# A decoder block on one core: the orders of all engines set anew, the maxima of the scores split in two steps, later loads issued behind the tiles of probabilities times values

## The chip, the core and the metric

The kernel runs on one core of a Trainium2 chip. The core has a matrix engine (TensorE, PE in the profile, with its weight loads as PEld), VectorE (DVE), ScalarE (ACT), GpSimd (POOL) and a queue that issues transfers (SyncE, SP). Each engine works through its own list of instructions in order; they meet through semaphores. The metric is the device time of one execution in microseconds; the median of the runs is compared.

## The reference

Eight sequences of 128 tokens with 128 features go through three steps, each followed by adding the input and a layer norm: self-attention of 16 heads with relative positions, cross-attention over 77 context rows of the same batch, and a mixture of 16 experts of which each token uses the best two, beside a shared expert.

```python
content_score = jnp.einsum('bthd,bshd->bhts', q + u_bias, k)
pos_score = _rel_shift(jnp.einsum('bthd,phd->bhtp', q + v_bias, p))
attn = jax.nn.softmax((content_score + pos_score) / math.sqrt(dh), axis=-1)
ctx = jnp.einsum('bhts,bshd->bthd', attn, v).reshape(b, t, d)
...
topk_p, topk_i = jax.lax.top_k(probs, K)          # router, K = 2 of 16
y = jax.nn.silu(xf @ wg) * (xf @ wu) @ wd          # each expert
return (acc + y * c[:, None], None)
```

## The kernel before

**The start.** x is normed (stats on VectorE, power on GpSimd, xh), transposed (xT0 to xT3), and projected to queries and keys. Each is split into a high and a low half-precision part, and "jobs" copy them by matmul into the layout that the scores need. "fill" and "warm" steps are matmuls whose result nobody reads.

**Scores.** They are computed in 16 units of 128 x 1024 values in PSUM, three units at a time (SLOTS). For unit u: TensorE does scores(u) (48 matmuls). VectorE takes the maxima over keys in 32 x 32 blocks (L763), brings the four partitions' groups together (L766), merges them (L774) and splits the result in two parts (L776). TensorE subtracts it by 16 matmuls, shift(u). ScalarE takes the exponential twice (L594 in full precision, L598 in half precision), and GpSimd subtracts the one from the other (L465), so that the probabilities are a high and a low part, ph and pl. The queries of two units at a time (a pair) are copied by four transfers (L377) into one of three slots.

**Probabilities times values, "pv".** Units 0 to 7 make the first half of the tokens, 8 to 15 the second. pv0 to pv3 are the four tiles of the first half, pv4 to pv7 those of the second; each is 64 matmuls of 17 columns, and needs all units of its half. VectorE reads a tile out (L783, L784), GpSimd multiplies by the reciprocal (L500), then come transposes (ctxT), the output projection with residual (attn), the norm, the transposes of it (norm), cross-attention (cross, probs, mix) and the norm of that, whose transposes (next) feed the router (lg, router, pick) and the experts. The quarters 0 and 1 of the tokens (the first half) go through this while units 12 to 15 are still under way; quarters 2 and 3 go through it between the first experts.

**Experts.** There are two groups of 512 tokens, 9 steps each. gate_up(k) is six matmuls of 512 columns; ScalarE takes the tanh, VectorE makes two products (hidden, L818 and L831), GpSimd multiplies by the routing weights (L476), and down(k) adds four tiles to PSUM. The routing weights of a group go cw, transposed by TensorE (cwT), to DRAM and back, spread over partitions (L393, L400). The last three steps' downs are the "ends".

**What sets the order.** For each engine a table of step names is written out by hand or by a planner: PE_STEPS, ACT_STEPS, DVE_STEPS, POOL_STEPS (lines 257 to 290). A loop on each engine walks its table; a step waits only for the semaphores that it needs, and everything behind it on that engine waits with it. Transfers are issued on SP in program order: the pairs' query copies, with the context's two loads (ct, cn) between pairs 6 and 7, then the tie row, and the down weights (wd) once GpSimd has done unit 15. wd lies in the same memory as the full-precision exponentials (moe_c), ct in that of the keys' split (kp_c). On GpSimd, residual() adds the output bias to x in one instruction (L453).

## Time and profile before

| | |
|---|---|
| median of 3 runs | 161.84 us (161.84 to 166.42) |
| the profiled execution's own time | 162.31 us |
| its span on the core | 160.5 us |
| TensorE busy | 138.9 us (87%) |
| VectorE busy | 114.0 us (71%) |
| ScalarE busy | 84.8 us (53%) |
| GpSimd busy | 91.7 us (57%) |
| transfers | 10.86 MB, mean 68 GB/s |

Times in rows are microseconds from the start of the span. A busy TensorE is not TensorE at its peak: its matmuls are pipelined and their ends are modelled. The idle time in front of an instruction stands in brackets with what ended it; "issue" there is time in which the engine waited for nothing that the profile shows.

### The profile page before, as it was taken

Reading aid. Unit: us, or ns where it says so; the run is one execution under the profiler, and the core shown is the slowest. Engines: PE = TensorE matmul, PEld = TensorE weight load, DVE = VectorE, ACT = ScalarE, POOL = GpSimd, SP = SyncE. Lnnn points to the kernel's source line nnn. Section 1 sums busy time; section 2 is a strip of 40 time slices with the busy share of each in tenths; the row PEclk is TensorE's granted clock in tenths of the full one; section 3 lists DMA queues with packets and bytes.
Section 4 is the critical chain, followed back from the end, with each engine's and each line's share of the span. In section 5 each row is a group of like instructions: output and inputs, shape, how many; then the busy total and the mean of one; then the engine's idle time right before and its main releaser. Section 6 shows DMA issues by size and latency. Waiting matters only on the chain.

```text
span 160.5 us, 5140 instructions
## 1 busy us (share of the span) xinstructions
PE 138.9 (87%) x2080; PEld 107.8 (67%) x2080; DVE 114.0 (71%) x346; ACT 84.8 (53%) x159; POOL 91.7 (57%) x108
## 2 busy tenths in 40 slices
PE   6879899889979976959899579997999999999950
PEld 2344367577779876959555469685787998878840
DVE  6846629899999957295976512787578859968652
ACT  3787555978898820567686411334645612342302
POOL 8939900558996791572777723013745860279842
PEclk9999999999999999699999975599999999999998
DMA  4560143200231560000000400003761000265401
GB/s 152 166 273 0 44 90 79 59 4 2 54 85 26 149 130 11 4 4 6 2 0 0 141 14 4 0 0 86 208 200 43 0 4 0 83 206 185 127 0 65
DMA packets 8138, 10.86 MB, mean 68 GB/s; under 512 B 1579, under 2 KB 5267, under 8 KB 7987
## 3 DMA queue, kind: packets, MB, share of 16 engines
q1 hardware_dynamic: 7539, 10.02, 21.5%
q10 hardware_dynamic: 576, 0.53, 1.0%
q8 instruction: 16, 0.26, 0.7%
q14 instruction: 7, 0.06, 0.1%
HBM read 7.85 MB, written 0.59 MB: 53 GB/s over the span
## 4 chain that ended last, share of the span: by engine, by line
PE 57%; DVE 16%; ACT 8%; issue 7%; DMA 6%; POOL 3%; SPq 1%; ACTq 1%; DVEq 0%
PE ps L919 53%; DVE pm L763 5%; PE ps L1043 3%; DMA pe_sb<-in_pos_emb 3%; DVE nmf L774 2%; ACT moe_c L594 2%; DMA pl<-cw_d 2%; DVE pm L766 2%; ACT ph L598 2%; DVE nmf L776 1%; POOL pl L465 1%; SPq L400 1%; DMA cw_d<-cwT 1%; DVE st L685 1%; DVE q_c L727 1%
## 5 line engine op out<-in xcount | busy, mean ns | idle before, releaser
L465 POOL TENSOR_TENSOR pl<-moe_c,ph 128x512 f16<-128x512 f32 x32 | 36.2, 1156 | 19.3 <-ACT ph L598 19.3
L919 PEld LDWEIGHTS ps<-qd,kp 128*128 128x128 f16 x768 | 25.3, 100 | 2.6 <-issue 1.4
L919 PE MATMUL ps<-qd,kp 128*128 128x32 f16 (+1 forms) x768 | 26.2, 196 | 0.9 <-issue 0.8
L763 DVE TRANSPOSE_TENSOR_REDUCE pm<-ps 128x32 f32<-128x1024 f32 x16 | 19.9, 1246 | 8.1 <-PE ps L919 7.8
L416 POOL TENSOR_TENSOR rstd<-ve,half 128x2 f32<-128x2 f32 x16 | 11.1, 694 | 24.8 <-DVE ve L690 24.7
L476 POOL TENSOR_TENSOR ph<-ph,pl 128x512 f32<-128x512 f32 x16 | 20.3, 1280 | 7.9 <-DMA pl<-cw_d 5.4
L594 ACT ACTIVATE moe_c<-ps 128x1024 f32<-128x1024 f32 x16 | 16.5, 1032 | 12.2 <-PE ps L919 11.5
L919 PE MATMUL ps<-moe_c,ph 128*128 128x128 f32 x144 | 19.0, 279 | 1.1 <-POOL ph L476 1.0
L919 PEld LDWEIGHTS ps<-moe_c,ph 128*128 128x128 f32 x144 | 17.4, 191 | 2.6 <-issue 1.3
L659 ACT ACTIVATE ph<-ps 128x512 f32<-128x512 f32 x18 | 10.6, 595 | 14.1 <-PE ps L919 14.1
L919 PE MATMUL ps<-i_warm 128*128 128x512 bf16 x55 | 16.3, 436 | 1.5 <-DVE i_warm L666 1.5
L598 ACT ACTIVATE ph<-ps 128x1024 f16<-128x1024 f32 x16 | 16.5, 1031 | 0.0
L919 PE MATMUL ps<-x2l,wfh 128*128 128x512 f32 x36 | 15.8, 438 | 0.8 <-DVE ph L818 0.8
L919 PE MATMUL ps<-x2h,wfh 128*128 128x512 f32 x36 | 14.6, 407 | 0.0
L919 PE MATMUL ps<-x2h,wfl 128*128 128x512 f32 x36 | 14.5, 404 | 0.0
L818 DVE SCALAR_TENSOR_TENSOR ph<-ph,ps 128x512 f32<-128x512 f32 x18 | 12.3, 682 | 2.1 <-ACT ph L659 2.1
L831 DVE SCALAR_TENSOR_TENSOR ph<-ph,ps 128x512 f32<-128x512 f32 x18 | 12.4, 686 | 1.8 <-POOL ph L476 1.2
L919 PE MATMUL ps<-i,nmf 128*128 128x64 bf16 x256 | 10.5, 196 | 3.5 <-DVE nmf L776 3.4
L919 PEld LDWEIGHTS ps<-i,nmf 128*128 128x128 bf16 x256 | 9.3, 100 | 6.0 <-issue 4.8
L919 PE MATMUL ps<-vp,pl 128*64 128x17 f16 x256 | 10.3, 183 | 2.3 <-issue 2.3
L919 PE MATMUL ps<-vp,ph 128*64 128x17 f16 x256 | 10.5, 184 | 1.9 <-issue 1.5
L919 PEld LDWEIGHTS ps<-vp,ph 128*64 128x64 f16 x256 | 9.8, 123 | 3.1 <-issue 3.0
(129 smaller groups left out, 254.9 us busy)
## 6 DMA issues: line engine op xcount, KB each, us to landing
pl<-cw_d SPq DMA_DIRECT2D x32, 128.0 KB, 3.0
qd<-q_dn SPq DMA_DIRECT2D x32, 64.0 KB, 2.1
ph<-in_w_ffn SPq DMA_DIRECT2D x1, 1152.0 KB, 5.0
moe_c<-in_w_down SPq DMA_DIRECT2D x1, 576.0 KB, 5.2
x_sb<-in_x SPq DMA_DIRECT2D x2, 256.0 KB, 3.2
out<-pl SPq DMA_DIRECT2D x4, 128.0 KB, 1.8
wp<-in_w_proj ACTq DMA_DIRECT2D x1, 320.0 KB, 5.0
kp_c<-in_ctx_t SPq DMA_DIRECT2D x1, 308.0 KB
```

Source lines behind the costliest of these rows:

```text
L416: nc.gpsimd.tensor_tensor(rstd[:, q * QN:(q + 1) * QN], ve[:, q * QN:(q + 1) * QN], half[:, q * QN:(q + 1) * QN], ALU.pow).then_inc(rstd_r ...
L465: last = nc.gpsimd.tensor_tensor(lo, p32[:, u % 2, k * 512:(k + 1) * 512].rearrange("p (n i) -> p n i", i=CI), hi, ALU.subtract)
L476: nc.gpsimd.tensor_tensor(hh[:, k % 3, :], gu[:, k % 3, :], cwr[:, n % CW_SLOTS, :], ALU.mult).then_inc(hid_ready, 1)
L594: nc.scalar.activation(p32[:, u % 2, :].rearrange("p (k n) -> p k n", k=2), unit(u), ACT.Exp, scale=SC).then_inc(p_f32, 1)
L598: nc.scalar.activation(ph[:, ih, heads, :, i0:i0 + CI].rearrange("p h b i -> p (h b) i"), unit(u).rearrange("p k (n i) -> p (k n) i", i=CI ...
L659: nc.scalar.activation(th[:, n % 3, :], ps[:, n % 2, :], ACT.Tanh, scale=0.5).then_inc(th_ready, 1)
L763: link(nc.vector.tensor_reduce(pm[:, m, 0, :], unit(u).rearrange("p k (n c) -> p (k n) c", c=BLK), AX, ALU.max, apply_transpose=True))
L766: last = nc.vector.tensor_reduce(pm[0:BLK, m, q, :], pm[BLK * q:BLK * (q + 1), m, 0, :].rearrange("p (n o) -> p n o", o=1), AX, ALU.max)
L818: nc.vector.scalar_tensor_tensor(out=ga[:, m, :], in0=th[:, m, :], scalar=1.0, in1=ps[:, k % 2, :], op0=ALU.add, op1=ALU.mult).then_inc(ga ...
L831: nc.vector.scalar_tensor_tensor(out=dst[:, m, :], in0=ga[:, m, :], scalar=0.5, in1=ps[:, 2 + k % 2, :], op0=ALU.mult, op1=ALU.mult).then_ ...
L919: return nc.tensor.matmul(o, w, r, start=start, stop=stop, skip_group_check=True)
L1043: last = nc.tensor.transpose(ps[0:parts, mid(q), j * T:(j + 1) * T], src(q * QN + j), ident[:, :])
```

## The change

All four tables get another order. On VectorE the function maxima(u) is split: scores(u) takes the maxima in blocks and sends a new semaphore, peaks; merge(u) waits for it and does the rest. On SP the context's loads and the tie row stand behind all query copies and wait for four pv tiles; the down weights wait for eight pv tiles instead of for unit 15 on GpSimd. Tie row and down weights get a semaphore each (tie_in, wd_in) in place of a common one, so that the picks wait for the first alone and down for the second alone. The matmuls of the fill and warm steps go from 43 to 33 in all; every other instruction stays.

```diff
+HALF_TILES = 4
...
-            table0 xT0 fill2 xT1 query0 xT2 fill3 fill2 job0 fill2 xT3 key0 key1 job1 job2 job3 job4 job5 job6
...
+            table0 xT0 xT1 fill4 query0 xT2 xT3 job0 key0 fill1 key1 job1 job2 job3 job4 job5 job6 job7 job8
...
-                if pair == UH // 2 + PAIR_SLOTS - 1:
-                    sp.wait_ge(scores, UH)
-                    sp.dma_start(ct, ctx_t.rearrange("p (b s) -> p b s", b=B)).then_inc(ctx_in, 16)
-                    sp.dma_start(cn[0:S], ctx_n.rearrange("b s d -> s b d")).then_inc(ctx_in, 16)
-            sp.dma_start(tie, tie_d.partition_broadcast(P)).then_inc(moe_in, 16)
-            sp.wait_ge(p_lo, UNITS)
-            sp.dma_start(wd, w_down.rearrange("p (n c) -> p n c", c=D)).then_inc(moe_in, 16)
+            sp.wait_ge(pv_ps, HALF_TILES)
+            sp.dma_start(ct, ctx_t.rearrange("p (b s) -> p b s", b=B)).then_inc(ctx_in, 16)
+            sp.dma_start(cn[0:S], ctx_n.rearrange("b s d -> s b d")).then_inc(ctx_in, 16)
+            sp.dma_start(tie, tie_d.partition_broadcast(P)).then_inc(tie_in, 16)
+            sp.wait_ge(pv_ps, 2 * HALF_TILES)
+            sp.dma_start(wd, w_down.rearrange("p (n c) -> p n c", c=D)).then_inc(wd_in, 16)
...
-                link(nc.vector.tensor_reduce(pm[:, m, 0, :], unit(u).rearrange("p k (n c) -> p (k n) c", c=BLK), AX,
-                                             ALU.max, apply_transpose=True))
+                nc.vector.tensor_reduce(pm[:, m, 0, :], unit(u).rearrange("p k (n c) -> p (k n) c", c=BLK), AX,
+                                        ALU.max, apply_transpose=True).then_inc(peaks, 1)
+
+            def merge(u):
+
+                m = u % 2
+                dve.wait_ge(peaks, u + 1)
```

In the tables the pieces that matter most read, on VectorE, before "scores10 pv0 pv1 pv2 scores11 pv3 scores12 scores13 attn0 attn1 scores14 cross0 scores15" and now "scores10 pv0 merge10 scores11 pv1 pv2 merge11 scores12 pv3 merge12 scores13 merge13 scores14 attn0 attn1 merge14 cross0 scores15 merge15".

On TensorE, behind the third pv tile: `i,nmf` is a shift, `qd,kp` are scores, `vp,ph` and `vp,pl` are pv, `ident,xh` is ctxT. Before:

```order
L919 MATMUL ps<-vp,pl 64x17 x2
L919 MATMUL ps<-i,nmf 128x64 x16
L1043 MATMUL ps<-ident,xh 128x128 x2
L919 MATMUL ps<-qd,kp 128x4x16 x8
L919 MATMUL ps<-qd,kp 128x32 x16
L919 MATMUL ps<-qd,kp 128x4x16 x8
L919 MATMUL ps<-qd,kp 128x32 x16
L919 MATMUL ps<-i,nmf 128x64 x16
```

And now:

```order
L927 MATMUL ps<-vp,pl 64x17 x2
L927 MATMUL ps<-i,nmf 128x64 x16
L927 MATMUL ps<-qd,kp 128x4x16 x8
L927 MATMUL ps<-qd,kp 128x32 x16
L927 MATMUL ps<-qd,kp 128x4x16 x8
L927 MATMUL ps<-qd,kp 128x32 x16
L927 MATMUL ps<-i,nmf 128x64 x16
L927 MATMUL ps<-vp,ph 64x17 x2
```

Before, the last pv row is that of pv3, and the shift behind it is shift10, then ctxT0, scores12 and shift11. Now the pv row ahead of shift10 is that of pv2, and pv3 begins behind shift11.

On GpSimd, around the residual addition (`x_sb`): `pl` is a half of a unit's subtraction (two for each unit), `xh` the product of a pv tile, `rstd` and `off` a norm's power. Before:

```order
L465 TENSOR_TENSOR pl<-moe_c,ph 128x32x16 x6
L453 TENSOR_TENSOR x_sb<-x_sb,rw 128x1024
L465 TENSOR_TENSOR pl<-moe_c,ph 128x32x16 x14
L500 TENSOR_TENSOR xh<-xh,rec 128x128 x4
L465 TENSOR_TENSOR pl<-moe_c,ph 128x32x16 x4
L416 TENSOR_TENSOR rstd<-ve,half 128x2
```

And now:

```order
L466 TENSOR_TENSOR pl<-moe_c,ph 128x32x16 x18
L454 TENSOR_TENSOR x_sb<-x_sb,rw 128x1024
L501 TENSOR_TENSOR xh<-xh,rec 128x128
L466 TENSOR_TENSOR pl<-moe_c,ph 128x32x16 x2
L501 TENSOR_TENSOR xh<-xh,rec 128x128
L466 TENSOR_TENSOR pl<-moe_c,ph 128x32x16 x2
```

The residual moves from behind unit 2's subtraction to behind unit 8's, and each pv tile's product now stands between two units' subtractions.

On TensorE, between pv7 and the first gate_up: `wr,xnT` are lg0 and lg1, `i_warm` a warm step, `ident,xh` ctxT2, `x2l,wfh` the first matmul of gate_up0. Before:

```order
L919 MATMUL ps<-vp,pl 64x17 x2
L919 MATMUL ps<-wr,xnT 128x16 x4
L919 MATMUL ps<-i_warm 128x512 x3
L1043 MATMUL ps<-ident,xh 128x128 x2
L919 MATMUL ps<-x2l,wfh 128x512
```

And now, first what stands ahead of pv7 and then what stands behind it:

```order
L1051 MATMUL ps<-ident,x 128x128 x2
L927 MATMUL ps<-wr,xnT 128x16 x4
L927 MATMUL ps<-vp,ph 64x17 x2
L927 MATMUL ps<-vp,pl 64x17 x2
```

```order
L927 MATMUL ps<-vp,ph 64x17 x2
L927 MATMUL ps<-vp,pl 64x17 x2
L1051 MATMUL ps<-ident,xh 128x128 x2
L927 MATMUL ps<-x2l,wfh 128x512
L927 MATMUL ps<-x2h,wfl 128x512
```

lg0 and lg1 move ahead of pv7, and the three warm matmuls are gone.

## Rows read from the trace of the kernel before

**Rows 1.** The page: busy time, share and instructions; queues (packets, MB, share)
```profile
PE 138.9 (87%) x2080; PEld 107.8 (67%) x2080; DVE 114.0 (71%) x346; ACT 84.8 (53%) x159; POOL 91.7 (57%) x108
...
q8 instruction: 16, 0.26, 0.7%
```
**Rows 2.** Timeline of VectorE (start, us, engine, line, operation, out<-in), units 5, 6, 8
```profile
41.52 0.88 DVE L776 TENSOR_TENSOR nmf<-nmf 64x16 f32<-64x16 f32 x1
...
44.85 0.89 DVE L776 TENSOR_TENSOR nmf<-nmf 64x16 f32<-64x16 f32 x1
...
48.40 1.25 DVE L763 TRANSPOSE_TENSOR_REDUCE pm<-ps 128x32 f32<-128x1024 f32 x1
...
50.82 0.17 DVE L776 TENSOR_TENSOR nmf<-nmf 64x16 f32<-64x16 f32 x1
```
**Rows 3.** Timeline of GpSimd at the residual addition
```profile
38.89 2.36 POOL L453 TENSOR_TENSOR x_sb<-x_sb,rw 128x1024 f32<-128x1024 f32 x1
41.21 6.73 POOL L465 TENSOR_TENSOR pl<-moe_c,ph 128x512 f16<-128x512 f32 x6
```
**Rows 4.** Busy time by stretch: length, engines' busy us, clock granted, DMA, GB/s
```profile
57.70:83.30 25.60, 21.12 (x496) 17.94 (x493) 18.03 (x57) 12.98 (x22) 14.46 (x18) 0.93 0.05 13
94.20:104.40 10.20, 10.20 (x150) 8.33 (x150) 4.58 (x22) 2.52 (x7) 2.59 (x5) 0.50 0.02 3
```
**Rows 5.** Timeline of VectorE, units 10, 12 and 15
```profile
54.92 1.24 DVE L763 TRANSPOSE_TENSOR_REDUCE pm<-ps 128x32 f32<-128x1024 f32 x1
...
57.33 0.31 DVE L776 TENSOR_TENSOR nmf<-nmf 64x16 f32<-64x16 f32 x1
...
67.43 1.25 DVE L763 TRANSPOSE_TENSOR_REDUCE pm<-ps 128x32 f32<-128x1024 f32 x1 [2.92 <-PE ps L919]
...
83.05 0.17 DVE L776 TENSOR_TENSOR nmf<-nmf 64x16 f32<-64x16 f32 x1
```
**Rows 6.** Timeline of TensorE, pv0 to shift10
```profile
55.06 0.20 PE L919 MATMUL ps<-vp,ph 128*64 128x17 f16 x2
...
59.12 0.64 PE L919 MATMUL ps<-qd,kp 128*128 128x32 f16 x16 [0.82 <-issue]
...
63.12 0.20 PE L919 MATMUL ps<-vp,ph 128*64 128x17 f16 x2 [1.48 <-issue]
...
63.48 1.03 PE L919 MATMUL ps<-i,nmf 128*128 128x64 bf16 x16
```
**Rows 7.** Timeline of TensorE, scores12 and scores13
```profile
64.78 2.54 PE L919 MATMUL ps<-qd,kp 128*128 128x64 f16 x48
...
67.87 1.56 PE L919 MATMUL ps<-qd,kp 128*128 128x64 f16 x48
```
**Rows 8.** Timeline of TensorE, pv4 to gate_up0
```profile
89.26 0.20 PE L919 MATMUL ps<-vp,ph 128*64 128x17 f16 x2 [0.44 <-POOL pl L465]
...
93.38 0.20 PE L919 MATMUL ps<-vp,pl 128*64 128x17 f16 x2 [2.27 <-issue]
...
100.17 1.44 PE L919 MATMUL ps<-i_warm 128*128 128x512 bf16 x3
...
101.69 0.78 PE L919 MATMUL ps<-x2l,wfh 128*128 128x512 f32 x1
```
**Rows 9.** Transfers from 88 to 99 us: GB/s in 40 slices; the load's landing
```profile
GB/s 0 0 0 0 0 0 0 177 117 117 268 385 385 436 134 84 0 34 17 34 17 0 0 60 0 0 0 0 0 0 0 0 0 0 0 0 0 60 0 0
...
moe_c<-in_w_down SPq DMA_DIRECT2D x1, 576.0 KB, 5.2
```
**Rows 10.** Timeline of TensorE at the start
```profile
9.34 1.10 PE L919 MATMUL ps<-xnT,wp 128*128 128x512 f32 x2 [0.81 <-ACT xnT L549]
...
10.49 1.24 PE L919 MATMUL ps<-i_warm 128*128 128x512 bf16 x5
```
**Rows 11.** Timeline of GpSimd, unit 15's subtraction and y1's power
```profile
86.84 2.27 POOL L465 TENSOR_TENSOR pl<-moe_c,ph 128x512 f16<-128x512 f32 x2 [1.15 <-ACT ph L598]
...
147.86 0.69 POOL L416 TENSOR_TENSOR rstd<-ve,half 128x2 f32<-128x2 f32 x1
```

More of the change, by code:

```diff
@@ L263, in decoder_block @@
-            shift13 attn1 scores15 norm0 warm2 warm4 norm1 cross0 warm4 shift14 warm5 cross1 probs0 warm5
-            shift15 mix0 probs1 warm2 warm6 mix1 warm1 warm2 pv4 pv5 next0 pv6 next1 pv7 lg0 lg1 warm3 ctxT2
-            gate_up0 ctxT3 attn2 gate_up1 cwT0 gate_up2 attn3 down0 norm2 gate_up3 gate_up4 norm3 cross2
-            gate_up5 cross3 probs2 down1 mix2 down2 probs3 down3 gate_up6 mix3 next2 gate_up7 gate_up8 lg2 down4
-            next3 down5 lg3 down6 down7 gate_up9 down8 gate_up10 cwT1 down9 gate_up11 gate_up12 gate_up13
@@ new lines, in decoder_block @@
+            pv0 scores11 pv1 pv2 shift10 scores12 shift11 pv3 ctxT0 scores13 shift12 scores14 ctxT1 attn0
+            shift13 attn1 scores15 warm4 norm0 warm4 cross0 norm1 shift14 cross1 warm2 warm4 probs0 warm2
+            shift15 mix0 warm8 probs1 warm2 mix1 warm1 pv4 pv5 next0 warm1 pv6 next1 lg0 lg1 pv7 ctxT2 gate_up0
+            ctxT3 gate_up1 attn2 cwT0 gate_up2 attn3 gate_up3 norm2 down0 cross2 gate_up4 norm3 gate_up5 probs2
+            cross3 down1 mix2 probs3 gate_up6 down2 mix3 down3 next2 gate_up7 down4 gate_up8 next3 down5 lg2 lg3
@@ L285, in decoder_block @@
[L285 to L290 removed]
+            job21 shift4 job22 job23 shift5 job24 shift6 value0 job25 shift7 value1 shift8 shift9 shift10
@@ new lines, in decoder_block @@
+            shift11 ctxT0 shift12 ctxT1 shift13 attn0 norm0 attn1 norm1 cross0 shift14 probs0 cross1 shift15
+            probs1 mix0 mix1 next0 next1 router0 ctxT2 gate_up0 ctxT3 cwT0 gate_up1 attn2 gate_up2 norm2
+            gate_up3 attn3 cross2 gate_up4 norm3 gate_up5 probs2 cross3 probs3 gate_up6 mix2 next2 gate_up7 mix3
+            gate_up8 next3 router1 gate_up9 gate_up10 cwT1 gate_up11 gate_up12 gate_up13 gate_up14 gate_up15 y0
+            gate_up16 gate_up17 y1 y2""")
+        DVE_STEPS = steps("""
+            stats0 stats1 stats2 xh1 stats3 xh3 table0 qbias0 query0 key0 job1 job3 key1 job5 job7 scores0
+            merge0 scores1 merge1 scores2 merge2 query1 vbias1 scores3 merge3 scores4 merge4 scores5 merge5
+            scores6 merge6 scores7 merge7 scores8 merge8 scores9 value0 merge9 value1 scores10 pv0 merge10
+            scores11 pv1 pv2 merge11 scores12 pv3 merge12 scores13 merge13 scores14 attn0 attn1 merge14 cross0
+            scores15 merge15 cross1 mix0 mix1 pv4 pv5 pv6 router0 pv7 pick0 hidden0 attn2 hidden1 attn3 hidden2
+            cross2 hidden3 hidden4 cross3 hidden5 mix2 hidden6 mix3 hidden7 hidden8 router1 pick1 hidden9
+            hidden10 y0 hidden11 hidden12 hidden13 hidden14 hidden15 y1 hidden16 hidden17 y2 y3 out3""")
@@ new lines, in decoder_block @@
+        POOL_STEPS = steps("""
+            zero1 power0 power1 power2 power3 consts0 wffn0 shift0 shift1 shift2 shift3 shift4 shift5 shift6
+            shift7 shift8 residual0 pv0 shift9 pv1 shift10 pv2 shift11 pv3 shift12 attn0 attn1 shift13 shift14
+            shift15 mix0 mix1 pv4 rest0 rest1 pv5 pv6 pv7 attn2 attn3 hidden1 hidden2 hidden3 hidden4 mix2
+            hidden5 hidden6 mix3 hidden7 rest2 rest3 hidden8 hidden10 y0 hidden11 hidden12 hidden13 hidden14
+            hidden15 y1 hidden16 hidden17 y2 y3""")
@@ L834, in _ @@
             for stage, n in DVE_STEPS:
-                if stage == "stats":
+                if stage == "merge":
+                    merge(n)
+                elif stage == "stats":
                     dve.wait_ge(x_in[n // 2], 16)
```

37 lines of the change are left out of this document (10 added, 27 removed).

## The prediction

> **What bounds the kernel now.** I read the page first, then the busy time by stage, then the timelines of VectorE, TensorE and GpSimd around the waits. No engine bounds the whole span: TensorE is busy 87% [rows 1], but its limit changes by stage.
>
> Up to 57.7 us VectorE is the limit. A unit of scores costs it the maximum of 1.25 us and three small steps, 2.6 us from the start of unit 8's maximum to the end of its last step (48.40 to 50.99) [rows 2]. The last step, the subtraction of L776, takes 0.17 us there and 0.88 and 0.89 us in units 5 and 6 [rows 2]. It then ends where an instruction of GpSimd ends: GpSimd had done the residual addition at 38.89 to 41.25 and caught up with six subtractions in a row, 1.12 us each, whose borders lie at 42.3 and 45.7 [rows 3], and the two long steps end at 42.40 and 45.74.
>
> From 57.7 to 83.3 us VectorE is busy only 18.03 of 25.60 us [rows 4]: it waits for TensorE, the longest time 2.92 us before unit 12's maximum at 67.43 [rows 5]. TensorE stands still inside runs of instructions that wait for no engine, which the profile calls issue: 0.82 us within scores11 and 1.48 us within pv3 [rows 6]. (pv is a tile of probabilities times values; scores, shift, pv, ctxT, next, lg and gate_up are the names of the order tables.) From 59.12 to 63.12 lie 16 + 112 matmuls, each with its weight load: 256 instructions. The page has 16 transfers of instructions with 0.26 MB in all, about 16 KB each, for a TensorE with 2080 matmuls and as many loads [rows 1]. I read it so: a transfer brings 256 instructions, and a new one can be had about every 4.0 us. A pv tile spends its 128 instructions in 1.0 us (two tiles from 55.06 to 57.08 [rows 6]), so two tiles in a row run the store empty.
>
> The consequence is bad because of the order. shift10, whose maxima were finished at 57.64, stands behind pv2 and pv3 and starts at 63.48 [rows 6]. And TensorE then runs at half its clock, 1.2 of 2.4 GHz, for a while: scores12 takes 2.54 us where scores13 takes 1.56 [rows 7]. Unit 15's last step ends at 83.22 [rows 5].
>
> The same happens again at pv4: 2.27 us of issue at 93.38 [rows 8], while the load of the down weights is moving at 268 to 436 GB/s [rows 9], and then a granted clock of 0.50 from 94.2 to 104.4 with TensorE busy all 10.2 us [rows 4]. After that TensorE is nearly full, and the last part ends on GpSimd's products.
>
> The trace's own time is 162.31 us, a span of 160.5 and 1.8 around it; the median of the runs shown is 161.84, 0.3% lower. The sum is made against 162.31.
>
> **The change part by part.**
>
> *Maxima and merge as two steps.* In 11 of 16 units merge stands right behind its maximum, the same instructions with the same wait. In the others a value, pv or attn step moves between the two, so the total on VectorE stays. Cost nothing by itself; it lets pv0 to pv2 be read out, and their banks be freed, while TensorE works on.
>
> *The start.* Five warm-up matmuls stand between xT2 and job0, two more before xT3 [rows 10], at 0.22 us each 1.5 us on TensorE's path to the keys. In the change four stand before query0, where TensorE waits 0.8 us anyway [rows 10], and one before key1. ScalarE does xT2 before query0's split, which makes that split 0.6 us later. The keys gain, the queries lose: I take 0.5 us gained (0 to 0.8).
>
> *The residual addition* goes behind unit 8's subtraction on GpSimd. The two blocked steps cost 0.71 + 0.72 us over the clean one; but GpSimd still works 2.27 us per unit of 2.6, so some steps will meet it again. I take 0.5 gained (0 to 1.4). Where it goes now, it can block unit 10's L776 by up to 2.36 us [rows 3]; the code gap in pv1 hides that. Without that gap it would cost about 1.5.
>
> *Units 10 to 15*, the main term. I carry durations of the rows through the new order, everything 1.0 us earlier from the two points above. TensorE does pv0 (54.1 to 55.1), scores11 (to 56.5) and most of pv1 until the code runs out at 57.3. It goes on at about 58.3, as 3.5 to 4.0 us lie between two supplies (59.12 is the supply before 63.12, and 128 matmuls ahead of 59.12 is the middle of pv0, at 55.6); pv2 ends at 59.5, and shift10 starts there, 4.0 earlier than 63.48. scores12 meets the next gap (supply at 62.3) and ends 62.7; shift11, pv3 and ctxT0 follow to 64.4; scores13 ends at 66.9 after the gap at 66.3; shift12, scores14, ctxT1, attn0 to 69.8; shift13, attn1, scores15 to 72.7. VectorE: merge13 ends 69.5, maximum 14 at 70.8, two statistics of 1.0 us 72.7, merge14 74.4 (with 0.4 of blocking), cross0 at 75.3 behind the norm on ScalarE, unit 15 done at 77.9. Against 83.22 that is 5.3, of which 1.0 is counted above: **4.3 gained**. Bounds: none gained, if gaps and waits eat it; at best VectorE never waits from maximum 10 on. Before, 54.92 to 83.22 are 28.3 us [rows 5]; its work in it is six units of 2.6, four pv outputs of 0.45 and two statistics, 19.5, so 8.8 gained at most. The remaining way to pv4 (exponentials and GpSimd's subtraction of 2.27, ending 89.11 before [rows 11]) is the same length.
>
> *pv4 to the first gate_up.* Before, 89.26 to 101.69 [rows 8]. The three warm matmuls ahead of ctxT2, 1.2 us at half clock [rows 8], go; one comes before pv6, 0.4. lg0 and lg1 stand ahead of pv7, which starts the router earlier, but VectorE reads pv7 out before pick0, so the picks, and gate_up2 behind them, still come after pv7: I take nothing for it. The load of the down weights now waits for the eighth pv tile. It overlapped the 2.27 us gap, which was 0.8 longer than the 1.48 us one; I take 0.6 of that back (0 to 1.45). Together **1.4 gained** (0.8 to 2.2).
>
> The Trainium skill (Runtime: NRT & Kernel Launch, section Instruction fetch mechanics) says the cost of crossing a 16 KiB block of instructions is mostly hidden. This trace disagrees: gaps of 1.48 and 2.27 us. By that page the move of the load would give 0 instead of 0.6, and the sum would be 156.7 instead of 156.1.
>
> *The loads themselves.* The down weights take 5.2 us to land [rows 9]; issued at pv7's end, about 94, they are there by 99.5. down0 stands behind gate_up3 now, about 103. That margin of 3 to 4 us is the cover; without it TensorE would wait behind down0 in order. The context loads are issued behind pv3 at 64 and are needed by cross0 near 75. They stood between the query copies of pairs 6 and 7 on the SP queue; the copies of pair 7 now go earlier. The tie row is far from its use. Cost nothing.
>
> *The expert part.* The same matmuls, which fill TensorE. One step is worse: y0's power, 0.9 us on GpSimd (0.69 for the first of its two steps, as y1's [rows 11]), stood ahead of hidden10, when GpSimd waited; now it is behind hidden10, where its products set the end. Less 0.4 of waits for transfers there: 0.5 lost (0 to 0.9).
>
> **Sum:** -0.5 - 0.5 - 4.3 - 1.4 + 0.5 = -6.2; 162.31 - 6.2 = **156.1 us**.
>
> **Rivals.**
>
> *The clock stays full behind pv4*, as it did behind pv0 and pv1. Then the 10.2 us at half speed come back in part: TensorE's work in them would take 5.1 less; I take two thirds, 3.5, as gate_up2 also waits for the picks that VectorE makes behind pv7. 152.6. For it: pv7 now ends a shorter stretch, and gate_up comes sooner. Against: pv4 to pv7 are still nearly side by side with a gap in them.
>
> *The gain is lost before pv4.* The new stretch has three code gaps where there were two, and VectorE takes cross0 and attn1 in order ahead of units 15 and 14, so a late ScalarE or GpSimd holds the maxima. If each of units 12 to 15 comes 0.8 later than in my walk, 3.2 of the 4.3 go: 159.3, no change that can be told.
>
> *Slower: the clock falls at pv1's gap and stays half up to pv4.* The work of TensorE from shift10 to scores15 is 14.2 us at full clock; by scores12 against scores13 (2.37 to 1.40 us between starts [rows 7]) it becomes 24, while the 3.1 us of gaps vanish: 7.1 lost. The 27 warm-ups there, 0.22 us each, cost 5.9 more. 156.1 + 13 = 169. It decides if the granted clock is under 0.6 over 58 to 80. For it: half clock followed a 1.48 us gap, and the change takes ten warm-up matmuls away in all. Against: there scores13 was at full clock again, after scores12 had run without a gap.
>
> **How the numbers follow.** Forecast 0.48, full clock 0.22, gain lost 0.20, slow clock 0.05, the rest 0.05 spread evenly. Forecast alone: 154 to 158.3. With the bounds of the terms and the two near rivals the range is 151.0 to 160.5, which leaves out the slow clock and the ends of the others. About 2% is what a measurement of this kernel can tell from no change. Faster by over 2% is below 158.6: forecast, full clock and a part of the lost gain, 0.76. Within 2%: most of the lost gain, 0.18. Slower: 0.06.
>
> **What would show it.** Right: shift10 starts before 61 and no longer behind pv3; unit 15's last step ends near 78; pv4 starts near 84; no issue gap over 2 us inside pv5; the first gate_up near 94. The residual on GpSimd at 55 to 59, and VectorE's L776 short in units 4 to 9. The forecast is wrong if gaps called issue sum to over 5 us between 54 and 73, if cross0 is read later than 77 or if TensorE waits at down0 for the weights.

## The result, and the profile after

| | before | changed |
|---|---|---|
| median of the runs shown | 161.84 us | 152.07 us (149.31 to 153.81) |
| the profiled execution: time, span | 162.31, 160.5 us | 153.81, 152.0 us |
| TensorE busy | 138.9 us (87%) | 135.6 us (89%) |
| VectorE busy | 114.0 us (71%) | 114.4 us (75%) |
| GpSimd busy | 91.7 us (57%) | 91.7 us (60%) |

The ratio of the runs is 0.9285, with a 95% interval of 0.9161 to 0.9409: some 7% less, where 156.1 us (3.8% less) was forecast. It compares the faster executions of each kernel alone, and those of the changed one (149.31 and 150.91, 150.1 on average) lie just under the range of 151.0 to 160.5, which holds the median of all four. Executions of the changed program differ among themselves by up to 5 us, and a good part of what follows is about why; the profile of the changed kernel below is of the slowest of the four.

The page after: busy time, the granted clock in 40 slices, the transfers of instructions.

```profile
PE 135.6 (89%) x2067; PEld 106.2 (70%) x2070; DVE 114.4 (75%) x346; ACT 84.6 (56%) x159; POOL 91.7 (60%) x108
...
PEclk9999999999999999999999655599999999999996
...
q8 instruction: 16, 0.26, 0.7%
```

The timeline of VectorE after, units 5, 6, 9, 10 and 15 (it answers to [rows 2, 5]; L782 is the old L776), and GpSimd's residual addition ([rows 3]):

```profile
40.38 0.17 DVE L782 TENSOR_TENSOR nmf<-nmf 64x16 f32<-64x16 f32 x1
...
43.06 0.17 DVE L782 TENSOR_TENSOR nmf<-nmf 64x16 f32<-64x16 f32 x1
...
51.80 0.17 DVE L782 TENSOR_TENSOR nmf<-nmf 64x16 f32<-64x16 f32 x1
...
55.69 1.18 DVE L782 TENSOR_TENSOR nmf<-nmf 64x16 f32<-64x16 f32 x1
...
77.00 0.17 DVE L782 TENSOR_TENSOR nmf<-nmf 64x16 f32<-64x16 f32 x1
```
```profile
54.49 2.35 POOL L454 TENSOR_TENSOR x_sb<-x_sb,rw 128x1024 f32<-128x1024 f32 x1
```

As foreseen, the long L782 steps of units 5 and 6 are short, and the residual, which ends at 56.84, now holds up unit 10's (1.18 us, to 56.87). Unit 9 is done at 51.97 (before 54.28), unit 15 at 77.17 (forecast 77.9, before 83.22).

The timeline of TensorE after: shift10 with the next two stops for instructions ([rows 6]), then pv4, the stop in pv5, gate_up0 ([rows 8]) and gate_up2:

```profile
57.51 0.64 PE L927 MATMUL ps<-i,nmf 128*128 128x64 bf16 x16
...
59.58 0.55 PE L927 MATMUL ps<-qd,kp 128*128 128x32 f16 x13 [0.41 <-issue]
...
64.06 0.64 PE L927 MATMUL ps<-qd,kp 128*128 128x32 f16 x16 [0.51 <-issue]
...
82.73 0.20 PE L927 MATMUL ps<-vp,ph 128*64 128x17 f16 x2 [0.31 <-POOL pl L466]
...
86.00 0.23 PE L927 MATMUL ps<-vp,pl 128*64 128x17 f16 x2 [1.29 <-issue]
...
93.95 0.78 PE L927 MATMUL ps<-x2l,wfh 128*128 128x512 f32 x1
...
99.94 0.48 PE L927 MATMUL ps<-x2l,wfh 128*128 128x512 f32 x1
```

Busy time by stretch after ([rows 4]): length, busy us and instructions of PE, PEld, DVE, ACT, POOL, then the granted clock (1.00 is 2.4 GHz, 0.50 is 1.2), DMA share, GB/s.

```profile
57.70:77.30 19.60, 17.13 (x391) 14.25 (x390) 16.90 (x55) 12.74 (x22) 13.68 (x17) 1.00 0.14 38
...
84.90:98.60 13.70, 12.08 (x168) 10.64 (x169) 6.17 (x28) 3.77 (x10) 3.06 (x7) 0.50 0.14 45
```

shift10 starts 6.0 earlier, no longer behind pv3, and the clock is full up to pv4. Behind pv4 TensorE again stops in pv5 and again runs at half its clock, for 13.7 us (10.2 before). The stop begins at 84.7 and the clock is down from 84.9, so most of the stop lies behind the fall of the clock. The load of the down weights moves later: the page's line on it has 3.8 us to landing (5.2 before), and no matmul of down waits for it.

By stage, from the profiled executions. The second column of "changed" is another execution of the same kernel (e1 below), in which TensorE didn't stop in pv5. gate_up2's start before and in e1:

```profile
106.84 0.47 PE L919 MATMUL ps<-x2l,wfh 128*128 128x512 f32 x1
```
```profile
95.43 0.48 PE L927 MATMUL ps<-x2l,wfh 128*128 128x512 f32 x1
```

| stretch | before | changed | changed, e1 | forecast of the difference |
|---|---|---|---|---|
| start to pv4 | 89.26 | 82.73 | 83.05 | -5.3 |
| pv4 to gate_up2's start | 17.58 | 17.21 | 12.38 | -1.4 (up to gate_up0) |
| gate_up2's start to the end | 53.7 | 52.1 | 52.1 | +0.5 |
| span | 160.5 | 152.0 | 147.6 | -6.2 |

### The profile page after: what moved, and what is told of

Read it like the earlier page. It is cut to its first block, busy times and chain, and to the rows that moved or that the text cites. A ratio compares the mean times of both kernels' runs of the same rounds, so it can differ in the third digit from the quotient of the medians.

```text
span 152.0 us, 5117 instructions
## 1 busy us (share of the span) xinstructions
PE 135.6 (89%) x2067; PEld 106.2 (70%) x2070; DVE 114.4 (75%) x346; ACT 84.6 (56%) x159; POOL 91.7 (60%) x108
## 4 chain that ended last, share of the span: by engine, by line
PE 56%; DVE 18%; issue 7%; ACT 6%; DMA 5%; POOL 5%; SPq 0%; DVEq 0%; POOLq 0%
PE ps L927 52%; DVE pm L764 5%; PE ps L1051 3%; DMA x_sb<-in_x 2%; DVE nmf L780 2%; DVE st L686 2%; DMA pl<-cw_d 2%; DVE pm L772 2%; POOL ph L477 2%; POOL pl L466 1%; POOL rstd L417 1%; ACT ph L599 1%; ACT moe_c L595 1%; DVE mv L689 1%; DVE xh L698 1%
## 5 line engine op out<-in xcount | busy, mean ns | idle before, releaser
L927 PEld LDWEIGHTS ps<-qd,kp 128*128 128x128 f16 x768 | 24.1, 98 | 3.2 <-issue 2.0
L927 PE MATMUL ps<-qd,kp 128*128 128x32 f16 (+1 forms) x768 | 25.4, 193 | 1.0 <-issue 0.9
L927 PEld LDWEIGHTS ps<-moe_c,ph 128*128 128x128 f32 x144 | 17.6, 191 | 2.8 <-issue 1.2
L927 PE MATMUL ps<-x2l,wfh 128*128 128x512 f32 x36 | 16.4, 456 | 0.0
L927 PE MATMUL ps<-x2h,wfl 128*128 128x512 f32 x36 | 14.8, 412 | 0.0
L927 PE MATMUL ps<-i_warm 128*128 128x512 bf16 x42 | 13.2, 448 | 1.6 <-DVE i_warm L667 1.5
L837 DVE SCALAR_TENSOR_TENSOR ph<-ph,ps 128x512 f32<-128x512 f32 x18 | 12.4, 687 | 2.5 <-POOL ph L477 1.9
L927 PEld LDWEIGHTS ps<-vp,pl 128*64 128x64 f16 x256 | 10.1, 125 | 1.4 <-issue 1.4
```

The source lines that it names most:

```text
L837: nc.vector.scalar_tensor_tensor(out=dst[:, m, :], in0=ga[:, m, :], scalar=0.5, in1=ps[:, 2 + k % 2, :], op0=ALU.mult, op1=ALU.mult).then_ ...
L927: return nc.tensor.matmul(o, w, r, start=start, stop=stop, skip_group_check=True)
```

## The experiments

Each kernel is the changed one with the edit shown; six executions of each. Kernels that ran beside each other on one chip: e1 to e4, e5 to e8, e9 to e12, e13 to e16, e17 with e18.

### The changed kernel twice more (e1, e17)

> The changed kernel, unaltered, for its spread and as the measure for the three others. Theory A (the stretch at half clock behind pv4 varies from execution to execution and its length is what makes 149.3 or 153.8 us of one program): the profiled execution shows full clock up to pv4, half clock for some length behind it, and the span follows that length, 152.0 us where it is 13.65 us and about 147.5 where the mean clock is 0.995, so about 0.33 us of span for each us at half clock. Theory B (the spread has another source, such as loads): the span does not follow that length; an execution of about 148 us can have 10 us or more at half clock.

> The changed kernel, unaltered, beside the next run on the same chip. Theory A (the pause in pv5 comes in some executions and not in others): times from 149 to 155 us, median 151 to 153. Theory B (the earlier spread was one of chips or jobs): all executions within 1.5 us.

e1: 149.36 to 154.69, median 151.44. e17: 149.56 to 154.70, median 153.73. So the spread belongs to the program and not to a chip (theory A of e17, whose median lies above A's 153). The kernel before, run beside e17, spreads as widely: 158.88 to 164.86. The times of the two profiles differ in one stretch. TensorE in e1, pv4, gate_up0, then the stretch from pv4 to gate_up2; below it the same stretch of e17, in which TensorE stopped in pv5 for 1.85 us:

```profile
83.05 0.20 PE L927 MATMUL ps<-vp,ph 128*64 128x17 f16 x2 [0.31 <-POOL pl L466]
...
89.98 0.51 PE L927 MATMUL ps<-x2l,wfh 128*128 128x512 f32 x1
...
83.00:95.40 12.40, 11.88 (x292) 10.36 (x293) 8.45 (x39) 4.54 (x12) 4.59 (x10) 0.86 0.15 50
```
```profile
82.80:100.60 17.80, 15.41 (x293) 13.68 (x294) 8.47 (x38) 4.65 (x12) 4.55 (x10) 0.62 0.11 36
```

The same work takes 12.4 us at a clock of 0.86 and 17.8 us at 0.62. Before and behind this stretch the two agree within 0.3 us. Theory A holds for the place, but its factor of 0.33 us of span for each us at half clock is too small for these two, since the stop in pv5 comes on top.

The transfers of instructions tell the two kinds apart. These rows show what the queues moved from 72 to 88 us, in 40 slices of 0.4 us, in e1 and then in e17; all of it is instructions:

```profile
GB/s 0 0 0 0 0 0 0 0 0 0 0 0 0 0 0 0 0 0 0 41 0 0 0 0 0 0 0 0 0 0 0 0 0 41 0 0 0 0 0 0
```
```profile
GB/s 0 0 0 0 0 0 0 0 0 0 0 0 0 0 0 0 0 0 0 0 0 0 0 0 0 0 0 0 0 0 41 0 0 0 0 0 0 0 0 41
```

In e1 a transfer starts at 79.8, 3.3 us ahead of pv4; in e17 it starts at 84.3, 1.4 us behind pv4's start, and the stop ends behind it. All the profiles fall into these two kinds. In eight (before, changed, e2, e4, e5, e8, e11, e17) the transfer starts 0.9 to 1.9 us behind pv4's start, and seven of them stop in pv5 for 1.3 to 2.5 us; the eighth, e11, has warm-ups there. In the other twelve it starts 2.7 to 6.4 us ahead of pv4, and none stops in pv5 for 0.5 us or more.

### What moved pv4 by 6.5 us (e2, e3, e9)

```diff
 e2: GpSimd's order
- shift2 shift3 ... shift8 residual0 pv0 shift9
+ shift2 residual0 shift3 ... shift8 pv0 shift9
 e3: all engines' orders from unit 10 to pv4 as before (TensorE's shown)
- pv0 scores11 pv1 pv2 shift10 scores12 shift11 pv3 ctxT0 scores13 ...
+ pv0 pv1 scores11 pv2 pv3 shift10 ctxT0 scores12 shift11 ctxT1 scores13 ...
 e9: both
```

> The changed kernel with one step put back: GpSimd's residual addition stands behind unit 2's subtraction again, as in the kernel before. Theory A (in units 3 to 9 the blocked subtraction of the merge on VectorE is the whole difference of about 1.7 us that the changed kernel shows there): unit 9's merge ends 1.2 to 1.7 us later than in the changed kernel (51.97), two or three of the L782 instructions of units 3 to 9 take 0.8 to 0.9 us instead of 0.17, and unit 10's, which was 1.18 us, is short; the time rises by 0.5 to 1.5 us. Theory B (the prediction's own figure): 0.5 us later at unit 9, and next to nothing in the time.

> The changed kernel with the orders of all engines between unit 10 and pv4 put back as they stood before (pv0 pv1 scores11 pv2 pv3 shift10 on TensorE, the warm-up matmuls there too, merges right behind their maxima); start, residual, loads and everything behind pv4 stay changed. Theory A (the order is what gains 4.2 us between unit 10 and pv4, by two supplies of instructions that hold TensorE up less, and by shift10 no longer behind pv3): an issue gap of 1 us or more comes back within pv3, shift10 starts 4 to 6 us behind the end of unit 10's merge instead of 0.6, pv4 starts 3.5 to 4.5 us later than 82.7, and the time rises by 3.5 to 4.5 us. Theory B (the order itself is not it, the earlier start and the shifted code borders are): pv4 within 1.5 us of 82.7 and the time within 1.5 us.

> The changed kernel with both put back: the residual addition behind unit 2's subtraction and the orders from unit 10 to pv4 as before; start, loads and everything behind pv4 stay changed. Put back alone, the residual moved pv4 by 0.9 to 1.2 us and the middle by 2.6 to 2.9, while the changed kernel is 6.2 to 6.5 ahead of the one before there, 0.6 of it from the start. Theory A (the two help each other: the earlier units are worth little without the new order, and the reverse): pv4 starts at 88 to 89 us, 5 to 6 later than in the changed kernel. Theory B (they add up, and what is missing to 6.4 comes from the loads or from the kind of the execution): pv4 starts at 86.3 to 87.2.

| | unit 9 done | unit 15 done | pv4 | median (lowest to highest) |
|---|---|---|---|---|
| changed, e1 | 51.99 | 77.48 | 83.05 | 151.44 (149.36 to 154.69) |
| e2, residual back | 54.06 | 78.34 | 83.90 | 155.73 (150.52 to 158.54) |
| e3, middle back | 51.99 | 79.61 | 85.65 | 151.97 (151.20 to 155.41) |
| e9, both back | 55.57 | 82.34 | 88.38 | 155.27 (154.80 to 160.48) |

The timelines of GpSimd and of VectorE in e2 at the residual addition:

```profile
37.64 2.34 POOL L454 TENSOR_TENSOR x_sb<-x_sb,rw 128x1024 f32<-128x1024 f32 x1
```
```profile
37.76 2.25 DVE L782 TENSOR_TENSOR nmf<-nmf 64x16 f32<-64x16 f32 x1
```

In e2 one merge step of 0.17 us takes as long as the residual beside it and ends with it. The units come 2.1 us later (theory A, but in one long step instead of two or three, and more than its 1.2 to 1.7), but only 0.9 of it is left at unit 15 and at pv4; the waits that follow take up the rest. e3 loses 2.6 at pv4, between its two theories; its two stops there are only 0.6 us each, and shift10 starts 3.7 behind its merge. Its time rises little: from pv4 to gate_up2 its profile needs 11.5 us at full clock, and the half clock lies from 59.4 to 66.2 instead, where it may have a part in the 2.6:

```profile
85.70:97.20 11.50, 10.55 (x293) 9.15 (x293) 7.19 (x34) 4.63 (x12) 4.52 (x10) 1.00 0.16 54
59.40:66.20 6.80, 6.17 (x114) 5.93 (x109) 4.15 (x11) 2.57 (x3) 3.47 (x6) 0.50 0.42 105
```

Together (e9) they lose 5.3, more than 0.9 + 2.6, as theory A has it. But its profile doesn't show that the two help each other: unit 9, up to which the orders of e9 and e2 are the same, is already 1.5 later than in e2. TensorE ran there at half its clock, and VectorE waited 1.44 us for a unit's scores:

```profile
41.00:44.40 3.40, 3.40 (x52) 2.87 (x51) 1.82 (x8) 2.34 (x3) 2.77 (x4) 0.50 0.37 83
```
```profile
44.17 1.25 DVE L764 TRANSPOSE_TENSOR_REDUCE pm<-ps 128x32 f32<-128x1024 f32 x1 [1.44 <-PE ps L927]
```

Taken off in full, these 1.5 leave pv4 at 86.9, which is theory B; how much of them is left at pv4 isn't shown, so the two theories stay undecided. Of the 6.2 gained at pv4 in e1, single edits account for 0.6 at the start, 0.9 and 2.6 here and 0.6 to 0.9 below; the rest stays open.

### The split (e10, e15)

```diff
 e10: VectorE's order
- scores9 value0 merge9 value1 scores10 pv0 merge10 scores11 pv1 pv2 merge11 scores12 pv3 merge12 ...
+ scores9 merge9 value0 value1 scores10 merge10 pv0 scores11 merge11 pv1 pv2 scores12 merge12 pv3 ...
- scores14 attn0 attn1 merge14 cross0
+ scores14 merge14 attn0 attn1 cross0
 e15: as e10, but
+ attn0 attn1 scores14 merge14 cross0
```

> The changed kernel with each merge right behind its maximum on VectorE (value0, value1, pv0 to pv3, attn0 and attn1 no longer stand between the two); all else is unchanged. Theory A (the prediction: the split costs and brings nothing by itself): pv4 within 0.5 us of 82.7 to 83.1 and the time within 0.5 us for executions of the same kind. Theory B (the split is what frees the pv banks and lets TensorE go on): pv1 or pv2 wait for a bank, unit 15 ends 1 us or more later, and the time rises by 1 to 2 us.

> As the run without the split, but attn0 and attn1 on VectorE stand ahead of maximum 14, where they stood in the kernel before. Theory A (the split as such is worth nothing, the run without it lost 2.1 to 2.4 us because the statistics came behind merge 14 and all that hangs on the first norm with them): pv4 at 82.7 to 83.5, unit 15 done by 78. Theory B (the split is needed: between maximum 14 and merge 14 the statistics cost nothing, ahead of the maximum they delay it, behind the merge they delay cross0): pv4 at 84 to 85.5 again.

pv4 comes at 85.17 in e10 and at 83.61 in e15 (82.7 to 83.1 with the split); medians 154.35 and 153.10. In e10 TensorE waits for the norm that hangs on the late statistics:

```profile
75.05 0.41 PE L1051 MATMUL ps<-ident,q_c 128*128 128x128 f32 x2 [1.69 <-ACT q_c L541]
```

So most of e10's loss is the place of attn0 and attn1, and 0.6 to 0.9 us is the split's own: it lets the two statistics run where they hold up neither maximum 14 nor cross0. e10 has theory B's size without its cause, a wait for a bank; e15 ends between its theories, just behind A's 83.5. The forecast had the split at nothing.

### The loads (e4)

```diff
 e4: SyncE, in short
+ if pair == UH // 2 + PAIR_SLOTS - 1: sp.wait_ge(scores, UH); load ct, cn
- sp.wait_ge(pv_ps, HALF_TILES); load ct, cn; load tie
- sp.wait_ge(pv_ps, 2 * HALF_TILES); load wd
+ load tie; sp.wait_ge(p_lo, UNITS); load wd
```

> The changed kernel with the loads issued where they were before: context rows behind pair 6's query copies, the down weights as soon as the last low half of the probabilities is made, so just as pv4 starts. Theory A (the load of the down weights delays the instructions that TensorE fetches in pv5): the issue gap inside pv5 grows from 1.29 to about 2.2 us, the first gate_up comes 0.6 to 1.0 us later, the time rises by as much. Theory B (the two gaps differ by where the code border falls, not by the load): the gap stays within 0.3 us of 1.29 and the time within 0.5 us.

TensorE's stop in pv5 grew to 2.49 us, and with the late load no profile had more than 1.85:

```profile
87.53 0.20 PE L928 MATMUL ps<-vp,pl 128*64 128x17 f16 x2 [2.49 <-issue]
```

pv4 is at 83.06, so nothing ahead of it hangs on the loads. The median is 155.61 (150.63 to 157.25), 4.2 above e1's, which is more than the stop's growth; theory A has the place and, by this one profile, part of the size. How often the stop comes may have changed too: the six executions don't tell that.

### What the stop in pv5 hangs on (e5, e6, e7, e16)

```diff
 e5: TensorE's order of waits
- pe.wait_ge(consts_set, 5)      in every shift,    pe.wait_ge(copies_set, 4) in every copy job
+ if u == 0: ...                                    if n == 0: ...
 e6: the warm-ups at the start
- 12 of 512 columns
+ 9 of 512 columns, 23 of one column
 e7
- mix1 warm1 pv4 pv5 next0
+ mix1 warm1 pv4 warm6 pv5 next0
 e16: 16 warm-ups ahead of pv4, each of 512 columns, as four of 128
- scores15 warm4 norm0 warm4 cross0 norm1 shift14 cross1 warm2 warm4 probs0 warm2
+ scores15 thin4 norm0 thin4 cross0 norm1 shift14 cross1 thin2 thin4 probs0 thin2
```

> The changed kernel without waits of TensorE that an earlier wait already covers (consts_set in all shifts but the first, copies_set in all copy jobs but the first): the same work with up to 40 instructions fewer on TensorE ahead of pv4, so every border at which new instructions are needed falls up to 20 matmuls later in the program. Theory A (the gap in pv5 depends on where the border falls): the border that fell on the 49th matmul of pv5 now falls at its end or behind it, where TensorE waits for the normed rows anyway; the gap inside pv5 and the long stretch at half clock behind it are gone, and the six executions lie near 149.4 us. Theory B (the borders' place is indifferent, the transfer is now and then late for another reason): the spread stays 149 to 155 us, and where a gap shows it is about as long, 1.3 to 2.7 us.

> The changed kernel with three of the first twelve warm-up matmuls replaced by 23 matmuls of one column, so 40 instructions more on TensorE from the start: every border falls 20 matmuls earlier in the program (in pv5 on its 29th matmul instead of the 49th). The start may move by a few tenths. Theory A (the border's place decides, above all that of the border before it, near the wait of pv4): the gap in pv5 is absent in more executions or in all, the time near 149.5; or, if the border's move makes it worse, present in all, near 154. Either way the six executions lie closer together than 149 to 155. Theory B: the same spread of 149 to 155 us.

> The changed kernel with six warm-up matmuls (0.22 us each at full clock, 1.3 us in all) between pv4 and pv5. Theory A (TensorE's pause in pv5 is what brings the half clock behind it, and its length is set by a transfer that was asked for at pv4): the pause is filled by the warm-ups, the granted clock stays 1.0 from pv4 to gate_up1 in nearly all executions, the first gate_up comes at 91 to 92 us and the time is 149 to 151 us with less spread. Theory B (half clock comes from the kind of work in pv4 to pv7, not from the pause): the stretch at 0.50 stays 10 us or more in the slower executions and the time is 1.3 us above that of the changed kernel.

> The changed kernel with nothing but 16 warm-up matmuls ahead of pv4 cut into four of 128 columns each: the same columns, 96 instructions more, so the borders of the code behind them fall 48 matmuls earlier; the covered waits stay in and no warm-ups stand between pv4 and pv5. Theory A (where the border falls against pv4's wait decides on the pause in pv5): no pause of 1 us or more in pv5, six executions between 149 and 151 us. Theory B (the transfer is late now and then wherever the border falls): spread 149 to 155 us as in the changed kernel.

| | pv4 | transfer of instructions starts, from pv4 | stop in pv5 (profile) | pv4 to gate_up2 | median (lowest to highest) |
|---|---|---|---|---|---|
| e5, fewer instructions | 81.51 | 1.1 behind | 1.57, nine matmuls later | 17.7 | 153.68 (153.11 to 155.72) |
| e6, 40 more from the start | 83.35 | 3.8 ahead | none | 14.7 | 152.40 (149.82 to 155.41) |
| e7, warm-ups behind pv4 | 83.17 | 3.2 ahead | none | 13.8 | 151.26 (150.28 to 152.05) |
| e16, 96 more ahead of pv4 | 82.15 | 6.4 ahead | none (0.69 later) | 15.8 | 150.18 (149.08 to 152.22) |

```profile
85.19 0.18 PE L927 MATMUL ps<-vp,pl 128*64 128x17 f16 x1 [1.57 <-issue]
```

That row is e5's. The edit took out 18 instructions (of the 40 waits left out, 18 were instructions of their own: the trace has 121 such in e1 and 103 in e5), and the stop, which lies at the same matmul in the changed kernel, e2, e4, e8 and e17, moved by nine matmuls, which with their weight loads are 18 instructions: the border's place sets where the stop falls. But it stayed in pv5, so theory A's time failed: every execution is at 153 us or more, though pv4 is 1.2 to 1.5 us earlier. e16, where the border lies 48 matmuls earlier, has no stop there and six executions within 3.2 us: theory A but for two (151.44 and 152.22) above its 151. e6 cost 1.0 us at the start; its executions spread over 5.6 us, which is theory B. In e7 the warm-ups cost 1.3 us, and the executions lie within 1.8 us: theory A, if up to 1 us above its times. Its profile, with an early transfer, had no stop to fill; that the warm-ups fill one shows in e11 below.

### Half clock without a stop (e13, e14), and the expert part (e8, e13, e14)

```diff
 e8: all engines' orders from pv4 to the end as before
 e13: TensorE
- gate_up2 attn3 gate_up3 norm2 down0 cross2
+ gate_up2 attn3 down0 norm2 gate_up3 cross2
 e14: VectorE and GpSimd
- hidden9 hidden10 y0 hidden11        hidden8 hidden10 y0 hidden11
+ hidden9 y0 hidden10 hidden11        hidden8 y0 hidden10 hidden11
```

> The changed kernel with the orders of all engines from pv4 on put back as they stood before (three warm-ups ahead of ctxT2, lg0 and lg1 behind pv7, y0's power ahead of hidden10, merges and loads stay changed). Theory A (the prediction: the order behind pv4 is worth 0.8 us up to the first gate_up, and y0's place costs 0.5 at the end): the time is 0.3 to 1 us above that of the changed kernel in executions of the same kind. Theory B (the order behind pv4 is a main part of the gain, since it gains about 2 us in the expert part too): 2 to 4 us above it.

> The changed kernel with gate_up3 on TensorE behind down0 and norm2 again, as before. Theory A (in the kernel before TensorE waited behind down0 and norm2 for VectorE and ScalarE, 1.1 us in all, and the new place of gate_up3 fills that wait): gate_up3 starts about 4.3 us behind gate_up2 instead of 2.1, the waits of 0.8 and 0.3 us come back, lg3 ends 22 us behind gate_up2 instead of 20.7, and the time from gate_up2 to the end is 53 to 53.7 instead of 52.1. Theory B (another of the moves there is the gain): lg3 within 0.3 us of 20.7 behind gate_up2, and 52.1 to 52.4 to the end.

> The changed kernel with y0's statistics and power ahead of hidden10 again, on VectorE and GpSimd. Theory A (the prediction: its power of 0.9 us behind hidden10 sets the end later, so the old place gains 0.5): from gate_up2 to the end 51.6 instead of 52.1. Theory B (hidden10 waits for the transfer of the expert weights until 12.0 us after lg3's end in either order and the steps behind it have room for the power): 52.1 within 0.2 either way.

Up to pv4, at 83.00 in both, e13 and e14 run alike, and neither has a stop of over 0.5 us in pv5. Pv4 to gate_up2 in e13, then in e14, and e14's stretch at half clock:

```profile
83.00:95.40 12.40, 11.78 (x293) 10.37 (x294) 8.46 (x38) 4.53 (x12) 4.52 (x10) 0.86 0.16 50
```
```profile
83.00:97.80 14.80, 14.31 (x293) 12.93 (x294) 8.47 (x38) 4.53 (x12) 4.53 (x10) 0.65 0.13 42
...
85.40:95.70 10.30, 9.81 (x151) 8.79 (x150) 4.81 (x25) 3.21 (x10) 2.83 (x6) 0.50 0.18 59
```

e13 has a shorter time at half clock, and the difference is worth 2.4 us here. In e14 the half clock came with TensorE busy 9.81 of 10.30 us and no stop ahead of it. The stop is therefore not its only cause. What else is, stays open: each of the seven profiles with the stop runs 10.2 us or more at half clock behind pv4, and so do three of the thirteen without it (e6, e14, e16).

From gate_up2 to the end: 52.1 in the changed kernel, 54.7 in e8, 52.8 in e13, 52.2 in e14. In the kernel before TensorE waited there behind down0 and norm2, as the view of its waits from 104 to 130 us shows; the same view of the changed kernel, from 97 to 122, is empty, and e13's has one wait:

```profile
PE ps L919 <- DVE ph L818: 0.8, 1, 0.8
PE ps L1043 <- ACT x L540: 0.3, 1, 0.3
```
```profile
PE ps L1051 <- ACT q_c L541: 0.5, 1, 0.5
```

So gate_up3's place is worth at most 0.6 of it, between e13's theories: one wait of 0.5 us came back, but kernels whose order behind pv4 is the changed one take 52.0 to 52.9 us for this part (e15, e10). The rest lies in the other moves of that part, which were only put back together (e8: median 155.56, 153.18 to 158.01; theory B). y0's place is worth nothing (theory B): hidden10 waits for its transferred expert weights in either order, 10.56 us in the changed kernel, and in e14 still 3.29 us behind y0's power:

```profile
132.64 1.28 POOL L477 TENSOR_TENSOR ph<-ph,pl 128x512 f32<-128x512 f32 x1 [10.56 <-DMA pl<-cw_d]
```
```profile
130.54 1.29 POOL L477 TENSOR_TENSOR ph<-ph,pl 128x512 f32<-128x512 f32 x1 [3.29 <-DMA pl<-cw_d]
```

Behind hidden10 the power delays the next products, but there is room for it: GpSimd makes five of them in a row in the changed kernel, and has gaps of 0.23, 0.30 and 0.44 us between them in e14.

```profile
134.80 6.42 POOL L477 TENSOR_TENSOR ph<-ph,pl 128x512 f32<-128x512 f32 x5
```
```profile
132.06 2.53 POOL L477 TENSOR_TENSOR ph<-ph,pl 128x512 f32<-128x512 f32 x2 [0.23 <-DMA pl<-cw_d]
134.89 2.52 POOL L477 TENSOR_TENSOR ph<-ph,pl 128x512 f32<-128x512 f32 x2 [0.30 <-issue]
137.84 1.29 POOL L477 TENSOR_TENSOR ph<-ph,pl 128x512 f32<-128x512 f32 x1 [0.44 <-PE ps L927]
```

e13's and e14's medians (153.58 and 153.81) don't rank them: within each the executions differ by more than the edit.

### Edits taken together (e11, e12, e18)

e11 is e5 and e7 together, e12 is e5, e7 and e16, e18 is e5 and e16 without the warm-ups between pv4 and pv5.

> The changed kernel with two of the edits above together: without the covered waits of TensorE (pv4 then started at 81.5 instead of 82.7 to 83.1, but TensorE paused 1.75 us in pv5 in every execution) and with six warm-up matmuls between pv4 and pv5. Theory A (the pause and the stretch at half clock behind pv4 are the price of the 153 us executions, and the warm-ups cover the pause): clock 1.0 up to gate_up1 but for a few us, time 149 to 150.5 us in all executions, below the changed kernel's median of 151.4 to 152.1. Theory B (the earlier pv4 is what brings the half clock, warm-ups or not): 10 us or more at 0.50, time 152 to 154 us.

> As the run before, and 16 of the warm-up matmuls ahead of pv4 are cut into four of 128 columns each (the same columns in all, 96 instructions more, so that the borders of the code fall 48 matmuls earlier than in the run before). Theory A (what counts behind pv4 is that TensorE is not left without instructions; with the border clear of pv4's wait the transfer comes in time and the warm-ups between pv4 and pv5 are then only a cost of 1.3 us): no pause in pv5 in any execution, time 149 to 150.5 us. Theory B (the cut warm-ups keep the clock less well, or cost time): half clock starts ahead of pv4 or pv4 comes later than 82, time 152 us or more.

> The covered waits of TensorE left out and the 16 warm-up matmuls ahead of pv4 cut into 64 of 128 columns; no warm-ups between pv4 and pv5. Theory A (with the border clear of pv4's wait the code comes in time, so the pause is gone without any filling): no pause of 1 us or more in pv5, all executions within 2.5 us, median 149 to 150.5 us and at least 1 us below the changed kernel beside it. Theory B (the warm-ups between pv4 and pv5 were what made those runs even): pause and times of 149 to 155 us as in the changed kernel.

e11: 150.00 (149.52 to 152.90), theory A but for the one execution of 152.90. That one was profiled: its transfer came 1.0 us behind pv4, and with the six warm-ups there TensorE had no stop. e12: 149.99 (149.11 to 152.34), no stop in pv5 in its profile; two executions above theory A's 150.5. e18: 148.26 (147.81 to 151.96), ratio to the kernel before 0.9256 (0.9196 to 0.9317), and beside it the changed kernel (e17) had 153.73. Five of e18's six executions lie below 149.9 us. TensorE in e18, pv4, and the stretch from pv4 to gate_up2:

```profile
81.72 0.20 PE L927 MATMUL ps<-vp,ph 128*64 128x17 f16 x2 [0.30 <-POOL pl L466]
...
81.70:95.80 14.10, 13.14 (x293) 11.73 (x294) 8.44 (x38) 4.53 (x12) 4.54 (x10) 0.76 0.13 44
```

pv4 is 1.1 us earlier than in the changed kernel, and there is no stop in pv5, filled or not, though the half clock is still there for a part of the stretch: e18 theory A, but for the execution of 151.96 and a median below its 149. The earlier pv4 is not the work of the waits that were left out: e11 and e12 leave out the same ones and have pv4 at 83.21 and 83.04. On the same chip the median is 5.5 us below that of the changed kernel, and the lowest of its times 1.8 us below the lowest there; it is the best version found. The transfer starts 5.4 to 6.4 us ahead of pv4 in all three kernels with the warm-ups cut (e12, e16, e18), so in e12 the warm-ups behind pv4 had nothing to fill.

## Why the prediction fell short

**The way to pv4 was right in its sum, in part by luck.** 5.3 was forecast and 6.5 (6.2 in e1) measured; unit 15 at 77.17 against 77.9. In the profiled execution the signs named held too, up to the first gate_up at 93.95 (near 94). The start gave 0.6 for 0.5. The terms behind it were cut wrongly: "I take 0.5 gained" for the residual is 2.1 at unit 9 and 0.9 at pv4 when put back alone, the order of units 10 to 15 is 2.6 alone instead of 4.3, and the two together are 5.3 where 4.8 stood, with up to 1.5 from a half clock in it. The walk also took the stops for instructions as 1.0 us and more; they were 0.41 and 0.51 (0.70 and 0.78 in e1).

**The step that failed is "pv4 to the first gate_up", 1.4 gained (0.8 to 2.2).** It took the stop in pv5 and the half clock behind it as fixed properties of the order, less 0.6 for the load. They come and go: up to gate_up2 it is 17.2 us (17.8 in e17) with both, 14.8 with the half clock alone, 12.4 with little of either, 11.5 at full clock throughout (e3), against 17.6 before. Up to the first gate_up, as the term has it, the gain is 1.2 in the profiled execution, which the term fits, 0.65 in e17 and 5.5 in e1; up to gate_up2 it runs from a loss of 0.2 to a gain of 5.2. So the bounds were too narrow at both ends, and e1's gain lies far outside them: its 3.8 more than forecast is over half of what its span is under the forecast. The rival of the full clock, 152.6 with a chance of 0.22, describes part of the executions; that it was the nearest to the median is luck, as an execution with most of the stretch at full clock (e1's) took 149.36. Its price of 3.5 compares with 2.4 for the half clock alone (e14 against e13, 3.3 against e3) and 4.8 to 5.4 with the stop. It should have been weighed as a thing that happens in some executions, not as one outcome or the other. The kernel before was profiled only with the stop, so whether the change makes the stop rarer isn't shown.

**"The same matmuls, which fill TensorE", 0.5 lost, had the wrong sign.** TensorE was not filled: 1.1 us of waits stood behind gate_up2 before. The part gains 1.6, and y0's place, the whole of the loss, is 0 within 0.1 (e14), because its power lies in the wait for a transfer in the one order and in the room behind it in the other. The row on y1's power gave the duration and nothing of the wait behind it.

**The load** was about right: 0.6 forecast, 0.6 to 1.2 measured on the stop (e4, one profile). **The split** at nothing missed 0.6 to 0.9. In the rival of the slow clock 24 less 14.2 less 3.1 is 6.7, not 7.1; its 169 stays.

**The Trainium skill** (Runtime: NRT & Kernel Launch, section Instruction fetch mechanics) calls the cost of crossing a 16 KiB block mostly hidden. In pv5 it was hidden where the transfer started ahead of pv4, and was 1.3 to 2.5 us where it started behind pv4 and nothing filled the stop. The long L782 beside the residual (2.25 instead of 0.17 us) is as the Trainium skill has it (SBUF — State Buffer, section Who interferes with whom): a VectorE instruction with two inputs in SBUF contends with a GpSimd instruction that reads there, for ports that only one of them can hold.

**Added up,** in the profiled execution: 1.2 more than forecast to pv4, 1.0 less from there to gate_up2, 2.1 more in the expert part, so 8.5 for 6.2. In e1: 0.9, 3.8 and 2.0 more, so 12.9.
